# Two cross-attentions with larger value blocks, another order of side work, and PSUM banks split 2 + 2 instead of 3 + 1

**Trace summary.** How to read it: one execution, slowest core, us unless ns; L and a number is a source line. 1 busy time by engine, 2 the same in 40 slices (tenths; PEclk the granted TensorE clock), 3 DMA queues, 4 the chain that set the end, 5 groups by cost and what they waited for, 6 DMA issues and landing times. The chain is left out here.

```text
span 2925.2 us, 39867 instructions
## 1 busy us (share of the span) xinstructions
PE 2314.0 (79%) x13688; PEld 1565.3 (54%) x13688; DVE 1574.4 (54%) x3566; ACT 1278.2 (44%) x2664; POOL 1230.0 (42%) x640
## 2 busy tenths in 40 slices
PE   2759999987775764299999996596999999998369
PEld 1546666644463343166676664375655555554346
DVE  2656777744455674566666661313655556551831
ACT  2544777752241451235555553242344444442223
POOL 2435555400030000138888886000477777776000
PEclk7987999998877887569999998697799999999679
DMA  5000000000210522400000000013000000000010
GB/s 186 1 23 12 1 12 1 1 6 27 94 64 20 118 61 43 156 16 1 18 1 18 1 1 7 22 36 77 1 1 23 1 23 1 0 1 0 1 35 30
DMA packets 54465, 83.57 MB, mean 29 GB/s; under 512 B 30476, under 2 KB 38556, under 8 KB 52592
## 3 DMA queue, kind: packets, MB, share of 16 engines
q1 hardware_dynamic: 54288, 81.30, 9.7%
HBM read 48.05 MB, written 20.64 MB: 23 GB/s over the span
## 5 line engine op out<-in xcount | busy, mean ns | idle before, releaser
L1178 POOL TENSOR_TENSOR l3cross_acc<-l3cross_PT,l3cross_acc 128x1024 f32<-128x1024 f32 (+1 forms) x176 | 417.5, 2372 | 115.9 <-ACT l3cross_PT L1324 92.8
L1178 POOL TENSOR_TENSOR l2cross_acc<-l2cross_PT,l2cross_acc 128x1024 f32<-128x1024 f32 (+1 forms) x176 | 418.7, 2379 | 33.1 <-ACT l2cross_PT L1324 10.0
L1371 DVE TENSOR_REDUCE l3cross_mx<-bank 128x1 f32<-128x400 f32 (+1 forms) x512 | 272.6, 565 | 221.6 <-PE bank L1271 211.6
L1324 ACT ACTIVATE l3cross_PT<-bank 128x512 f32<-128x512 f32 (+1 forms) x416 | 243.5, 598 | 319.5 <-PE bank L1261 309.3
L1371 DVE TENSOR_REDUCE l2cross_mx<-bank 128x1 f32<-128x400 f32 (+1 forms) x512 | 272.8, 569 | 166.6 <-PE bank L1271 159.0
L1324 ACT ACTIVATE l2cross_PT<-bank 128x512 f32<-128x512 f32 (+1 forms) x416 | 245.2, 600 | 211.2 <-PE bank L1261 206.7
L1006 DVE TENSOR_REDUCE l0cross_mx<-bank 128x1 f32<-128x400 f32 (+1 forms) x512 | 258.9, 566 | 127.6 <-PE bank L931 127.0
L974 ACT ACTIVATE l0cross_PT<-bank 128x512 f32<-128x512 f32 (+1 forms) x416 | 228.7, 605 | 108.4 <-PE bank L922 108.0
L1243 PE MATMUL bank<-l3cross_PT,l3cross_raw 128*64 128x512 f32 (+1 forms) x832 | 198.1, 621 | 3.4 <-DVE l3a_zT L1360 2.6
L931 PE MATMUL bank<-l0cross_K,l0cross_Q 128*128 128x400 f32 (+1 forms) x512 | 184.0, 393 | 9.5 <-POOL l0cross_K L850 8.9
L1258 PE MATMUL bank<-l3cross_Qh,l3cross_hi_lo 128*128 128x512 f32 (+1 forms) x416 | 182.8, 439 | 0.0
(11 more groups left out here) (519 smaller groups left out, 4664.0 us busy)
## 6 DMA issues: line engine op xcount, KB each, us to landing
ctx_tok<-split_tok SPq DMA_DIRECT2D x4, 1248.0 KB
l1cross_tok<-ctx_tok SPq DMA_DIRECT2D x4, 1248.0 KB
ctx_tok<-l2split_tok SPq DMA_DIRECT2D x4, 1248.0 KB
l2self_Q<-l2self_HIQ SPq DMA_DIRECT2D x32, 128.0 KB, 2.4
l2self_K<-l2self_HIK SPq DMA_DIRECT2D x32, 128.0 KB, 2.5
ctx_hi_lo<-split_hi_lo SPq DMA_DIRECT2D x4, 801.0 KB
l0cross_hi_lo<-ctx_hi_lo SPq DMA_DIRECT2D x4, 801.0 KB, 4.5
l1cross_hi_lo<-ctx_hi_lo SPq DMA_DIRECT2D x4, 801.0 KB
```

The lines of the kernel that those rows point to most:

```text
L1178: nc.gpsimd.tensor_tensor(o[0:r, :, :], x, y, ALU.add).then_inc(added, 1)
L1324: nc.scalar.activation(PT[0:r, tile % NP, 2 * hp:2 * hp + 2, :].rearrange("p h q -> p (h q)"), p_st[n % 3][0:r, :], ACT.Exp, scale=scale). ...
L1371: nc.vector.tensor_reduce(mx[u % 2][:, j, a, c:c + 1], p_s[s_at % 3][:, 0:CW[c]], AX.X, ALU.max).then_inc(max_done, 1)
```

**Timings so far.**

- median time of 3 runs: 2929.72 us
- profiled execution, its own time: 2926.88 us
- its span: 2925.2 us
- mean granted TensorE clock over the span: 0.871
- TensorE / VectorE / ScalarE / GpSimd busy, share of span: 79% / 54% / 44% / 42%
- l3cross, a stretch of one unit (2225 to 2262 us): TensorE / VectorE / ScalarE / GpSimd busy: 34.17 / 21.34 / 16.88 / 27.54 us of 37.00 us
- granted clock in that stretch: 0.95
- l2cross, a stretch of 38 us (1341 to 1379 us): the same: 36.81 / 23.19 / 22.58 / 33.42 us
- granted clock in that stretch: 1.00

**Reference program.**

```python
# third layer: heads of 32, on layer-normed x and context
q = jnp.einsum('bsc,hcd->bhsd', xn, wq)
k = jnp.einsum('btc,hcd->bhtd', yn, wk)
v = jnp.einsum('btc,hcd->bhtd', yn, wv)
a = jax.nn.softmax(jnp.einsum('bhsd,bhtd->bhst', q, k) * D ** (-0.5), axis=-1)
o = jnp.einsum('bhst,bhtd->bhsd', a, v)
...
# fourth layer: heads of 64
qh = (q @ Wq).reshape(B, N, NUM_HEADS, HEAD_DIM).transpose(0, 2, 1, 3)
kh = (kv @ Wk).reshape(B, M, NUM_HEADS, HEAD_DIM).transpose(0, 2, 1, 3)
vh = (kv @ Wv).reshape(B, M, NUM_HEADS, HEAD_DIM).transpose(0, 2, 1, 3)
scores = jnp.einsum('bhnd,bhmd->bhnm', qh, kh) * scale
attn = jax.nn.softmax(scores, axis=-1)
out = jnp.einsum('bhnm,bhmd->bhnd', attn, vh)
```

**Modification.** The value blocks become two, of 7 and 6 tiles, instead of three, of 5, 4 and 4. The score ring shrinks to two banks and the side work alternates between two banks. The side work gets other ticks: both Q projections stand at ticks 2 and 2.5 (the second behind the block of that tick on TensorE), the sums at 8 instead of 6, the maxima at 14 instead of 17, the V projections at 18, 20, 22 and 24. The reciprocals start at tick 9 instead of 7. ScalarE and VectorE take side work in the tick in which it is issued instead of the next one.

```diff
--- before.py
+++ after.py
@@ -1049,7 +1049,7 @@
     C0 = [0, 402, 802, 1202]
     NS = 4 * QT * len(CW)
     VG = [(0, 4), (4, 8), (8, 12), (12, CT)]
-    PB = [(0, 5), (5, 9), (9, CT)]
+    PB = [(0, 7), (7, CT)]
     NB = len(PB)
     NP = 12
     NADD = CT - 1
@@ -1061,29 +1061,25 @@
 
     misc = [(-1, "Q", u, k) for u in range(2) for k in range(2)]
     if values:
-        misc += [(n, "V", 0, k) for n, k in ((3, 0), (7, 1), (11, 2), (15, 3))]
-    misc += [(17, "M", 0, 0)]
+        misc += [(n, "V", 0, k) for n, k in ((3, 0), (7, 1), (11, 2), (13, 3))]
+    misc += [(15, "M", 0, 0)]
     for f in range(U + 1):
         at = (f + 1) * TICKS
         if f + 2 < U:
-            misc.append((at + 1, "Q", f + 2, 0))
+            misc += [(at + 2, "Q", f + 2, 0), (at + 2.5, "Q", f + 2, 1)]
         if f >= 1:
-            misc.append((at + 6, "N", f - 1, 0))
-        if f + 2 < U:
-            misc.append((at + 11, "Q", f + 2, 1))
+            misc.append((at + 8, "N", f - 1, 0))
+        if f + 1 < U:
+            misc.append((at + 14, "M", f + 1, 0))
         if values and f + 1 < U:
-            misc += [(at + 13, "V", f + 1, 0), (at + 15, "V", f + 1, 1)]
-        if f + 1 < U:
-            misc.append((at + 17, "M", f + 1, 0))
-        if values and f + 1 < U:
-            misc += [(at + 21, "V", f + 1, 2), (at + 23, "V", f + 1, 3)]
+            misc += [(at + 18 + 2 * k, "V", f + 1, k) for k in range(len(VG))]
     by_act, by_dve = [0], [0]
     for m in misc:
         by_act.append(by_act[-1] + (m[1] in "QV"))
         by_dve.append(by_dve[-1] + (m[1] == "Q"))
-    END = (U + 1) * TICKS + 10
+    END = (U + 1) * TICKS + 12
     block_at = {(u + 1) * TICKS + 2 * PB[k][1] + 2: (u, k) for u in range(U) for k in range(NB)}
-    recip_at = {(u + 2) * TICKS + 7 + k: (u, k) for u in range(U) for k in range(NR)}
+    recip_at = {(u + 2) * TICKS + 9 + k: (u, k) for u in range(U) for k in range(NR)}
 
     def block_of(tile):
         u, t = tile // CT, tile % CT
@@ -1115,10 +1111,10 @@
         PT = sb("PT", [P, NP, 4, T])
         acc = [sb(f"acc{s}", [P, 4, T]) for s in range(2)]
         rz = sb("rz", [P, ZW])
-        p_s = [g.bank[0], g.bank[1], g.bank[2]]
+        p_s = [g.bank[0], g.bank[1]]
         p_st = [g.bank[3], g.bank[4], g.bank[5]]
         p_z = g.bank[6][:, 0:ZW]
-        p_x = g.bank[7]
+        p_xs = [g.bank[7], g.bank[2]]
         names = ["ctx_in0", "ctx_in1", "consts", "w_split", "pair_mm", "pair_sb", "misc_mm", "evac_done", "q_low", "s_mm", "max_done", "negm_done",
                  "fold_done", "st_mm", "exp_done", "pv_done", "added", "recip_done", "y_done"]
         with stage(nc, name, *names) as (
@@ -1135,12 +1131,12 @@
 
             def misc_free(eng, n):
 
-                if n >= 1:
-                    _, kind, u, _ = misc[n - 1]
+                if n >= 2:
+                    _, kind, u, _ = misc[n - 2]
                     if kind == "Q":
-                        eng.wait_ge(q_low, by_dve[n])
+                        eng.wait_ge(q_low, by_dve[n - 1])
                     elif kind == "V":
-                        eng.wait_ge(evac_done, by_act[n])
+                        eng.wait_ge(evac_done, by_act[n - 1])
                     elif kind == "M":
                         eng.wait_ge(fold_done, 4 * u + 4)
                     else:
@@ -1203,6 +1199,7 @@
                     _, kind, u, k = misc[n]
                     b, gr = u // NG, u % NG
                     misc_free(pe, n)
+                    p_x = p_xs[n % 2]
                     if kind == "Q":
                         for j in range(2):
                             mm = nc.tensor.matmul(p_x[:, j * T:(j + 1) * T], ms[:, 4 * gr + 2 * k + j, :], normT[:, 0, b * T:(b + 1) * T],
@@ -1267,8 +1264,8 @@
                             last = max(n for n, m in enumerate(misc) if m[1] == "Q" and m[2] == u)
                             pe.wait_ge(evac_done, by_act[last + 1])
                             pe.wait_ge(ctx_in[u // NG % 2], 16 * LOADS * (u // NG // 2 + 1))
-                        after(pe, max_done, s_at - 2)
-                        nc.tensor.matmul(p_s[s_at % 3][:, 0:CW[c]], Qh[u % 3][:, j, a * P:(a + 1) * P],
+                        after(pe, max_done, s_at - 1)
+                        nc.tensor.matmul(p_s[s_at % 2][:, 0:CW[c]], Qh[u % 3][:, j, a * P:(a + 1) * P],
                                          hi_lo[u // NG % 2][:, C0[c]:C0[c] + CW[c]], start=True, stop=True,
                                          skip_group_check=True).then_inc(s_mm, 1)
                         s_at += 1
@@ -1277,6 +1274,9 @@
                         m_at += 1
                     if tick in block_at:
                         weigh(*block_at[tick])
+                    while m_at < len(misc) and misc[m_at][0] < tick + 1:
+                        project(m_at)
+                        m_at += 1
 
             @block.scalar
             def _(act):
@@ -1323,7 +1324,7 @@
                         r = keys(t)
                         nc.scalar.activation(PT[0:r, tile % NP, 2 * hp:2 * hp + 2, :].rearrange("p h q -> p (h q)"), p_st[n % 3][0:r, :],
                                              ACT.Exp, scale=scale).then_inc(exp_done, 1)
-                    while m_at < len(misc) and misc[m_at][0] <= tick - 1:
+                    while m_at < len(misc) and misc[m_at][0] < tick + 1:
                         if misc[m_at][1] in "QVM":
                             evacuate(m_at)
                         m_at += 1
@@ -1352,6 +1354,7 @@
                     b, gr = u // NG, u % NG
                     cols = slice(k * P, (k + 1) * P)
                     dve.wait_ge(misc_mm, n_at[u])
+                    p_x = p_xs[(n_at[u] - 1) % 2]
                     nc.vector.reciprocal(rz[:, cols], p_x[:, cols]).then_inc(recip_done, 1)
                     if k == NR - 1:
                         dve.wait_ge(pv_done, (u + 1) * NB)
@@ -1368,7 +1371,7 @@
                     while s_at < s_upto(tick + 1):
                         u, a, c, j = s_item(s_at)
                         dve.wait_ge(s_mm, s_at + 1)
-                        nc.vector.tensor_reduce(mx[u % 2][:, j, a, c:c + 1], p_s[s_at % 3][:, 0:CW[c]], AX.X, ALU.max).then_inc(max_done, 1)
+                        nc.vector.tensor_reduce(mx[u % 2][:, j, a, c:c + 1], p_s[s_at % 2][:, 0:CW[c]], AX.X, ALU.max).then_inc(max_done, 1)
                         s_at += 1
                         if s_at % NS == 0:
                             dve.wait_ge(max_done, s_at)
```

**Estimate beforehand.** Both changed stages were taken as bound by TensorE, busy over 90%. Terms -59 - 11 - 8 + 50 + 27 + 16 gave +15 us, less 12 us for stalls overlapping slack: no change that matters, 2933 us, range 2905 to 2957 us.

**Effect.** The edit cost 2.0% of the run time.

The changed kernel takes 2987.28 us (median of 4 runs, 2983.92 to 2991.88), the kernel before 2928.67 us beside it: a ratio of 1.0204, 95% interval 1.0187 to 1.022, or 58.6 us more. The profiled execution took 2984.64 us, its span is 2982.9 us, its mean granted clock 0.866 instead of 0.871.

What follows compares the result with a forecast made beforehand.

Steps and rivals of the forecast that it cites:

- The waits of side work for its bank go away: Last attention: 36.6 us of TensorE waits for the bank VectorE's reciprocals read would go; earlier stage: 10.6 us for V copies.
- The half clock behind those waits goes with them, 22 us back: Last attention: Q projections after each of 13 waits run at half clock, an estimated 1.7 us lost per wait, regained.
- Stalls on the ring of two, 93 us less 12 us of slack: Both stages: two score banks stall TensorE, 50 and 27 us around reciprocals plus 16 us; overlap with slack takes off 12.
- A tick with two scores: Both stages: each such tick adds about 0.13 us where VectorE is not idle.
- the whole term: Both stages: two-score ticks and the second Q projection holding VectorE up, together 0.5 us a unit, 16 us.
- Larger blocks save a little: Both stages: one block fewer saves an estimated 0.25 us a unit, 8 us over 32 units.
- The way to a slower kernel: Scattered stalls also let the clock fall in every unit, so the 1.7 us are not regained: 2955 us.

**Why the prediction was wrong.**

The measured outcome, 2987.28 against 2928.67 us, comes from the bank split together with the new order. With three banks for scores and one for side work put back, and order and blocks as changed, the kernel took 2912.95 us, so the split costs 74 us in this order; with the split alone in the old order it took 2927.01 us, so the new order with its blocks costs 60 us under the split. Neither costs anything alone: against the kernel before they gave -16 us (order and blocks) and -2 us (the split).

Two banks let TensorE run only two scores ahead of VectorE's maxima. With the split, the weight loads of the scores waited 175.4 us for the maxima in the old order and 191.3 us in the new one, against 35.7 us before. What differs is the clock. "Half clock" here counts windows of 1 us with a granted clock under 0.75, and the cost of the clock is the sum over all windows of 1 minus the granted clock, an estimate. In the old order the split took that cost from 39.1 us, both stages together, to 4.5 us, which with the bank waits of side work that went away paid for the new stalls. In the new order it rose to 57.5 us. That difference of 53 us is most of the 60. The new order puts VectorE's other work elsewhere: the four reciprocals of the fourth layer at ticks 9 to 12 instead of 7 to 10, and the Q projections at ticks 2 and 2.5 instead of 1 and 11, the second behind a block in which VectorE had been idle. Moving the reciprocals apart gained 31 us, moving the projections back to ticks 1 and 11 gained 31 us, and with the reciprocals early as well 43 us.

Step by step:

- **The waits of side work for its bank go away.** Right. 36.6 us of waits for the reciprocals' bank in the fourth layer and 10.6 us for the V copies in the third are gone.
- **The half clock behind those waits goes with them, 22 us back.** This is the step that failed. It was taken that only a long idle time, such as the 2.8 us of before, lowers the clock, and that gaps of up to 1 us would do so only in the unlikely case. In the changed kernel's fourth-layer stage a unit had gaps of 0.19, 0.83 and 0.47 us within 4 us, and then the granted clock was 0.50 to 0.70 for about 6 us, through a fourth gap and half of the block. Time at half clock went from 67 to 90 us in that stage and from 11 to 23 us in the other. By the clock's records that cost 12.7 and 5.7 us more than before instead of giving back 22: a difference of 40 us, most of the 54 us by which the forecast of 2933 us was short. With the split alone in the old order the step did hold: 67 us at half clock became 6, and by the clock's records 30 us came back in that stage. The Trainium skill, "TensorE: Matmul & The Clock Gate", section "A second HAM failure mode: psum-queue depth-cycling", describes such a case in a bf16 kernel: TensorE idles very briefly and often while it cycles through PSUM banks, and the clock swings between its two levels. The trace of this fp32 work agrees, with the gaps and the 0.50 just named; with the split alone, gaps of 0.37, 0.18 and 1.46 us left the clock at 1.00.
- **The size of the clock's part.** With the bank split alone in the old order, the fourth layer's stage had 100.5 us of waits for maxima, the changed kernel's 100.6 us, but 6 us at half clock instead of 90, and was 38.1 us shorter. By the clock's records the difference is worth 43 us, so the clock alone is enough for it, though the two kernels differ in order and blocks too. With the reciprocals moved apart the stage was at half clock for 26 us and 25.7 us shorter; with both Q projections ahead of the block, 44 us and 23.9 us shorter; with the Q projections at ticks 1 and 11 alone, 88 us and 7.1 us shorter; with the reciprocals early as well, 13 us and 34.8 us shorter. One kernel does not follow: with the reciprocals early and blocks of 5, 4 and 4 tiles it was 46 us at half clock and 3.7 us longer, with 118.5 us of waits for the maxima.
- **Stalls on the ring of two, 93 us less 12 us of slack.** The mechanism was right, and the size a little low. Taking the other terms from the measured 58.6 us leaves 95 us for it (58.6 + 36.6 + 10.6 + 8 - 18.4, with the forecast's 8 us for the saved block, which no run isolated), against the 81 forecast. With the split alone in the old order the same subtraction leaves 80 us (-1.8 + 36.6 + 10.6 + 34.6). A tick with two scores was put at 0.13 us; a pair of scores in one tick took 0.81 instead of 0.53 us, 0.28 more: the second score's weight load waited 0.40 us for the maxima and no longer ran under the matmul before. The second Q projection was named as one that holds VectorE up, but priced together with those ticks at 0.5 us a unit. Moving it ahead of the block alone gained 23 us, moving the two to ticks 1 and 11 gained 31 us, against 16 us for the whole term; part of both gains is clock.
- **Larger blocks save a little.** Right in sign. With the blocks put back to 5, 4 and 4 tiles, the changed kernel took 3024.60 us, 37 us more, since the earlier first block then waited 48.3 us for the reciprocals' product. The forecast had not seen that the new ticks of the reciprocals need the later block.
- **The way to a slower kernel** that was named, scattered stalls that lower the clock, is what happened, and it was priced too low: 2955 us took only the hoped gain away, while the clock became worse than before.

What stays open: why the third layer's stage took 570.7 us with the Q projections at ticks 1 and 11, and 584.0 us when its reciprocals were early as well; and what in the pattern of gaps decides whether the clock falls. A value block right behind the stalls is not what keeps it up. With the reciprocals at 7 to 10 and blocks of 5, 4 and 4 tiles, a gap of 1.69 us was followed at once by a block of 20 matmuls, and that block ran at a granted clock of 0.51. With the reciprocals at 7 to 10, the Q projections at 1 and 11 and blocks of 7 and 6, a gap of 1.46 us had no block right behind it and the clock stayed at 1.00. Of the kernels with two score banks, the fourth layer's stage spent under 15 us at half clock only in the two that had both the reciprocals at 7 to 10 and the Q projections at 1 and 11 (6 and 13 us, one with each set of blocks); with the projections alone moved back it was 88 us. Why the two together do it is not shown. Of the 17 us between the best of these variants of the changed kernel (2944.15 us) and the split alone in the old order (2927.01 us), nothing is assigned.

**What to carry to other kernels.**

A PSUM bank moved from one ring to another is worth only what the order of the consumer's work makes of it: before a ring is shortened, list what else its consumer must do in each tick, and keep the long items apart (31 us here). Many short stalls can put the work behind them at half clock, and that can cost more than the stalls (46.3 us by the clock's records against 38.5 us of idle TensorE in the fourth layer's stage). They do not always do so: forecast both cases, and read the granted clock of one unit before trusting either. Where two parts of a change meet on one engine, time each alone and both together: here -16, -2 and +59 us.

**What the runs showed of the hardware that was not expected.**

- The granted clock fell after gaps that were each under 0.9 us (0.50 at 2282 to 2286 us, after 0.19, 0.83 and 0.47 us of idle TensorE since 2276), and in two other kernels it stayed at 1.00 across a gap of 1.46 us. The length of the longest gap does not tell, nor does a value block right behind it: after a gap of 1.69 us such a block ran at 0.51.
- Equal waits can go with very different times: the fourth layer's stage had 100.5 us of waits of weight loads with the split alone and 100.6 us in the changed kernel, and these were stages of 636.1 and 674.2 us, with 6 and 90 us at half clock.
- A wait ahead of a weight load costs more than the matmul's idle time shows: a pair of scores that the view gives with no idle time in front took 0.81 instead of 0.53 us. The weight loads' waits of the fourth layer's stage grew by 82.4 us, the matmuls' idle time for the maxima only by 36.4 us (38.5 after 2.1). The Trainium skill, "TensorE: Matmul & The Clock Gate", section "Step-by-step: what each phase is for", says that weight loads are pulled ahead of running matmuls. The 0.53 us pair agrees; in the 0.81 us pair the second load started only at 2255.18 us, after its wait of 0.40 us, while that of the pair at 2251.75 us came in one piece with the first (0.42 us for both).
